# Reordering the work around a small attention and two mixing layers: old x and halo rows behind the heads, halves of the last value products sooner, a token's query on GpSimd

## The diff under test

- The first halves (the even head) of the last pair's products for groups 0 to 3 are issued in steps 58 to 60 instead of 61 and 62.
- The old x is put into its banks ahead of the last turn of the sums. The halo rows are normalised and turned behind the attention's own rows. The token's bias product takes the place of two warming matmuls ahead of the first ffn, and one warming matmul of the next two goes.
- In the attention among heads, the halo row and the token's projection come later on TensorE, the latter between the sums of tile 0 and tile 1. The token's query is summed by four halvings on GpSimd, and its bias is scaled on ScalarE, each on VectorE before. On VectorE, tile 0's maximum comes between the first and second product of tile 1, and tile 1's first value product, in two halves, comes ahead of the token's output. GpSimd starts its value product of tile 1 after VectorE's fold of tile 0.
- In the second ffn VectorE, not ScalarE, copies the halo column.

```diff
+EARLY_HALF = {0: 58, 1: 59, 2: 60, 3: 60}
...
-WARM_HEADS, WARM_PROJECTED, WARM_TURN, WARM_BIASED = 2, (2, 4), 1, 2
+WARM_HEADS, WARM_PROJECTED, WARM_TURN, WARM_BIASED = 2, 4, 1, 1
...
             at = first + (g if pair < PAIRS - 1 else g // 2)
             products.setdefault(at, []).append(("pv", pair, g))
+            if pair == PAIRS - 1 and g in EARLY_HALF:
+                products.setdefault(EARLY_HALF[g], []).append(("half", pair, g))
...
-            pool.wait_ge(t_dve, T_QUERY)
+            n = H * HD
+            pool.wait_ge(t_pool, T_DIAGONAL)
+            for step in range(3):
+                n //= 2
+                if step:
+                    pool.wait_ge(t_halved, step)
+                pool.tensor_tensor(t_prod[:, 0, 0:n], t_prod[:, 0, 0:n], t_prod[:, 0, n:2 * n], ALU.add).then_inc(t_halved, 1)
+            pool.wait_ge(t_halved, 3)
+            pool.tensor_tensor(t_q[:], t_prod[:, 0, 0:HD], t_prod[:, 0, HD:2 * HD], ALU.add).then_inc(t_halved, 1)
+            pool.wait_ge(t_halved, 4)
             pool.tensor_tensor(t_view(1), t_qkv[:, P:2 * P].rearrange("p (d g) -> p g d", g=H),
                                t_q[:].unsqueeze(1).to_broadcast([H, H, HD]), ALU.mult).then_inc(t_pool, 1)
...
             pool.wait_ge(t_act, T_EXP)
             pool.tensor_tensor(t_view(2), t_qkv[:, 2 * P:3 * P].rearrange("p (g d) -> p g d", d=HD),
                                t_e[:].unsqueeze(2).to_broadcast([H, H, HD]), ALU.mult).then_inc(t_pool, 1)
+            pool.wait_ge(hv_folded, 1)
             hv_last(1)
             head_sums(1)
...
-            copy_xTh(1)
             for t in range(QT):
                 act.wait_ge(rows_turned, nth(1, t))
                 act.activation(attnT[:, HALO + t * P:HALO + (t + 1) * P], turn_bank(t), ACT.Identity,
                                bias=col(BV)).then_inc(rows_copied, 1)
+            copy_xTh(1)
...
             def t_exp():
-                act.wait_ge(t_dve, T_BIAS)
+                act.wait_ge(t_dve, T_MAX)
+                act.activation(t_bias[:], t_max[:], ACT.Copy, scale=SCALE).then_inc(t_act, 1)
+                act.wait_ge(t_act, T_BIASED)
                 act.activation(t_e[:], t_s[:], ACT.Exp, scale=SCALE, bias=t_bias[:],
                                accum_out=t_den[:]).then_inc(t_act, 1)
...
-            copy_xTh(3)
...
-            halo_normal(1)
 
             dve.wait_ge(ring_taken, RING_AT["turn", turn] + 1)
             dve.wait_ge(attn_ready, QT * turn)
@@ -1086,6 +1101,7 @@
             dve.wait_ge(o_rden_ready, turn + 1)
             for q in range(QT):
                 dve.tensor_tensor(*divide_operands(turn, q), ALU.mult).then_inc(attn_ready, 1)
+            halo_normal(1)
...
+            def copy_xTh():
+
+                dve.wait_ge(rowh_turned, 3)
+                dve.tensor_scalar(xT[:, OWN0 - 1:OWN0], bank(5, CHUNK - HALO, CHUNK - HALO + 1), col(HAS_PREV), None,
+                                  ALU.mult).then_inc(xTh_last, 1)
...
-                for t in range(QT):
-                    copy_xT(f, t)
+                copy_xT(f, 0)
+                if f == 1:
+                    copy_xTh()
+                copy_xT(f, 1)
...
+            def qk_front(t):
                 dve.wait_ge(q_copied, t + 1)
                 dve.wait_ge(kv_copied, t + 1)
                 dve.tensor_tensor(*qk_operands(t, 0, QK_HALF), ALU.mult).then_inc(qk_first, 1)
+
+            def qk_rest(t):
...
             def v_first(t):
                 dve.wait_ge(he_ready, t + 1)
-                dve.tensor_tensor(*hv_operands(t, 0, HV_HALF), ALU.mult).then_inc(hv_first, 1)
+                for half in range(t + 1):
+                    n = HV_HALF // (t + 1)
+                    dve.tensor_tensor(*hv_operands(t, half * n, (half + 1) * n), ALU.mult).then_inc(hv_first, 1)
...
+            halo_normal(2)
+            qk_front(0)
+            qk_rest(0)
+            qk_front(1)
             below_max(0)
+            qk_rest(1)
             v_first(0)
             t_scores()
             below_max(1)
             v_rest(0)
+            v_first(1)
             t_output()
-            v_first(1)
             v_rest(1)
             head_quotients(0)
...
+            def product_e(pair, it, e):
 
                 g = group_of(it)
-                if it == 0 and pair == 0:
-
-                    pe.wait_ge(hp_ready, 1)
                 turn, at = turn_of(pair), VW * (pair - TURNS[turn_of(pair)][0])
                 first, last_pair = TURNS[turn][0], TURNS[turn][-1]
-                if it == 0 and pair == first and turn >= 2:
+                lead = STRIP * (2 * pair + e) - at
+                for k in range(2):
+                    s, t = 2 * e + k, 2 * g + k
+                    last = pe.matmul(acc_strips(turn)[STRIP * s:STRIP * (s + 1), :],
+                                     v32[:, t].rearrange("p h v -> p (h v)")[:, lead:lead + STRIP],
+                                     probs[:, pair % 2, e, t, :], start=(pair == first and it == 0),
+                                     stop=(pair == last_pair and it == GROUPS - 1))
+                return last
+
+            def product_half(pair, it):
+
+                pe.wait_ge(ring_taken, RING_AT["score", 2 * pair, it] + 1)
+                product_e(pair, it, 0)
+
+            def product_v(pair, it):
+
+                if it == 0 and pair == 0:
+
+                    pe.wait_ge(hp_ready, 1)
+                turn = turn_of(pair)
+                if it == 0 and pair == TURNS[turn][0] and turn >= 2:
                     pe.wait_ge(acc_copied, turn - 1)
                 pe.wait_ge(ring_taken, RING_AT["score", 2 * pair + 1, it] + 1)
-                for e in range(2):
-                    for k in range(2):
-                        s, t = 2 * e + k, 2 * g + k
-                        lead = STRIP * (2 * pair + e) - at
-                        last = pe.matmul(acc_strips(turn)[STRIP * s:STRIP * (s + 1), :],
-                                         v32[:, t].rearrange("p h v -> p (h v)")[:, lead:lead + STRIP],
-                                         probs[:, pair % 2, e, t, :], start=(pair == first and it == 0),
-                                         stop=(pair == last_pair and it == GROUPS - 1))
-                last.then_inc(pv_done, 1)
+                if not (pair == PAIRS - 1 and it in EARLY_HALF):
+                    product_e(pair, it, 0)
+                product_e(pair, it, 1).then_inc(pv_done, 1)
...
+                if o == ("turn", len(TURNS) - 1):
+                    pe.wait_ge(max_taken, MAX_ITEMS)
+                    pe.wait_ge(xb_ready, 1)
+                    for t in range(QT):
+                        take_x(t)
...
-            pe.wait_ge(max_taken, MAX_ITEMS)
+            keep_warm(WARM_HEADS)
+            pe.wait_ge(ring_taken, len(RING))
+            pe.wait_ge(attn_ready, QT * len(TURNS))
+            for t in range(QT):
+                turn_rows(attn, t)
             turn_halo(1)
-            keep_warm(WARM_HEADS)
-            pe.wait_ge(xb_ready, 1)
-            pe.wait_ge(ring_taken, len(RING))
-            for t in range(QT):
-                take_x(t, False)
-            pe.wait_ge(attn_ready, QT * len(TURNS))
-            for t in range(QT):
-                turn_rows(attn, t)
             for t in range(QT):
                 project(1, t, attnT[:, HALO + t * P:HALO + (t + 1) * P], late(WP))
             pe.wait_ge(w_mu_ready, 4)
             pe.wait_ge(xTh_ready, 1)
             receptance(OWN0 - 1, 1, psum[0:1, 5, 0:P]).then_inc(rh_ready, 1)
-            keep_warm(WARM_PROJECTED[0])
+            pe.matmul(psum[0:H, 7, 0:QKV], ident[:, 0:H], late(BQKV_ROW, 3), start=True, stop=False)
             first_half(0)
             pe.wait_ge(gateh_ready, 1)
             pe.matmul(psum[0:1, 5, P:2 * P], act2[:, HALO - 1:HALO], late(WVAL_T), start=True,
@@ -1626,7 +1662,6 @@
             for t in range(QT):
                 pe.wait_ge(gate_ready, nth(1, t))
                 pe.matmul(gate_bank(t, 0, QKV), ident, late(BQKV_ROW, 3), start=True, stop=False)
-            pe.matmul(psum[0:H, 7, 0:QKV], ident[:, 0:H], late(BQKV_ROW, 3), start=True, stop=False)
...
+            for t in range(QT):
+                take_x(t)
+                pe.matmul(x_bank(t), ident, late(BOUT_ROW), start=False, stop=False)
             turn_halo(2)
-            for t in range(QT):
-                take_x(t, False)
-                pe.matmul(x_bank(t), ident, late(BOUT_ROW), start=False, stop=False)
-            pe.wait_ge(xTh_ready, 2)
-            pe.matmul(psum[0:H, 7, 0:QKV], xT[:, OWN0 - 1:OWN0].to_broadcast([P, H]), late(WQKV, 3),
-                      start=False, stop=True).then_inc(qkv_ready, 1)
             for t in range(QT):
                 for d in range(QK_SLICES):
                     if d == 0:
@@ -1652,28 +1684,33 @@
                     last = pe.matmul(bank(t, 0, H * H), ident, prod[:, t, d * H * H:(d + 1) * H * H],
                                      start=(d == 0), stop=(d == QK_SLICES - 1))
```

(74 more changed lines are left out.)

## The computation

```python
x = x + attn_a(layernorm(x))   # 2048 tokens, 16 heads of 8, rotary q and k, softmax over all tokens
x = x + ffn(layernorm(x))
x = x + attn_b(layernorm(x))
x = x + ffn(layernorm(x))

def attn_b(x):                 # heads of ONE token attend to each other
    q, k, v = split(x @ W_qkv + b_qkv)             # each 16 heads x 8
    scores = einsum('bshd,bsgd->bshg', q, k) / sqrt(8)
    return einsum('bshg,bsgd->bshd', softmax(scores), v) @ W_out + b_out

def ffn(x):                    # needs each row and the row before it
    x_prev = shift down by one row
    r = sigmoid((mu_r * x + (1 - mu_r) * x_prev) @ W_r.T)
    k = relu((mu_k * x + (1 - mu_k) * x_prev) @ W_k.T) ** 2
    return r * (k @ W_v.T)
```

## Where the time went without the edit

| | before |
|---|---|
| time, median of 3 (us) | 168.27 (167.21 to 177.54) |
| time of the profiled execution (us) | 165.54 |
| its span, slowest core (us) | 163.7 |
| spans of the 8 cores (us) | 161.2 to 163.7 |
| TensorE busy | 147.4 us, 90% |
| VectorE busy | 127.4 us, 78% |
| ScalarE busy | 116.8 us, 71% |
| GpSimd busy | 65.4 us, 40% |

### Its profile

How to read it: one execution, slowest core, us unless ns; L and a number is a source line. 1 busy time by engine, 2 the same in 40 slices (tenths; PEclk the granted TensorE clock), 3 DMA queues, 4 the chain that set the end, 5 groups by cost and what they waited for, 6 DMA issues and landing times.

```text
span 163.7 us, 3588 instructions; the slowest of 8 cores (161.2 to 163.7 us)
## 1 busy us (share of the span) xinstructions
PE 147.4 (90%) x1320; PEld 71.2 (44%) x1320; DVE 127.4 (78%) x234; ACT 116.8 (71%) x245; POOL 65.4 (40%) x139
## 2 busy tenths in 40 slices
PE   7899987879999999999999999998968999868983
PEld 2355654223333343343333333332334747757842
DVE  6879867998889997989979999975035679896253
ACT  3488784479989997988988999989885754140161
POOL 8557959913523453266356621013000016680000
PEclk9999999999999999999999999999999999995699
DMA  5998025444334445222022100000000000000001
GB/s 150 246 315 258 18 69 154 93 60 71 62 56 68 64 68 211 24 28 20 5 28 24 22 7 0 6 0 2 4 0 0 4 0 0 0 0 0 0 4 32
DMA packets 5668, 8.90 MB, mean 54 GB/s; under 512 B 1982, under 2 KB 3152, under 8 KB 5648
## 3 DMA queue, kind: packets, MB, share of 16 engines
q1 hardware_dynamic: 3652, 7.09, 16.4%
q0 software_dynamic: 1568, 1.38, 7.6%
q10 hardware_dynamic: 432, 0.20, 0.5%
HBM read 5.59 MB, written 0.33 MB: 36 GB/s over the span
## 4 chain that ended last, share of the span: by engine, by line
PE 58%; ACT 14%; DVE 12%; POOL 8%; issue 5%; DVEq 0%; POOLq 0%
PE psum L1479 17%; PE psum L1459 11%; PE psum L1423 10%; ACT probs L797 6%; PE psum L1665 4%; ACT L659 2%; PE psum L1441 2%; POOL kst L416 2%; DVE v L974 2%; DVE probs L1177 1%; POOL k_parts L498 1%; POOL probs L494 1%; PE psum L1444 1%; PE psum L1585 1%; POOL probs L602 1%
## 5 line engine op out<-in xcount | busy, mean ns | idle before, releaser
L1026 DVE TENSOR_REDUCE mpart<-psum 128x1 f32<-128x1024 f32 x64 | 75.9, 1219 | 7.3 <-PE psum L1423 6.9
L797 ACT ACTIVATE probs<-psum 128x512 f32<-128x512 f32 x128 | 69.5, 595 | 7.2 <-PE psum L1459 4.5
L1479 PE MATMUL psum<-probs,v 128*32 128x256 f32 x512 | 40.0, 390 | 0.0
L1459 PE MATMUL psum<-qmx,kst 50*128 50x256 bf16 x256 | 25.0, 270 | 1.4 <-ACT probs L797 0.4
L1423 PE MATMUL psum<-kst,qst 50*128 50x512 bf16 x128 | 24.6, 386 | 0.3 <-ACT kst L702 0.2
L416 POOL DMA_DIRECT2D kst<-k_parts x42 | 24.4, 590 | 0.4 <-POOL k_parts L498 0.3
L549 POOL CAST nmax_p<-nmax 128x4 bf16<-128x4 f32 x16 | 3.2, 200 | 48.2 <-DVE nmax L1033 48.2
L1423 PEld LDWEIGHTS psum<-kst,qst 50*128 50x128 bf16 x128 | 6.1, 92 | 25.2 <-issue 21.5
L1479 PEld LDWEIGHTS psum<-probs,v 128*32 128x32 f32 x512 | 10.8, 108 | 12.6 <-issue 10.4
L1459 PEld LDWEIGHTS psum<-qmx,kst 50*128 50x128 bf16 x256 | 9.5, 93 | 12.0 <-ACT probs L797 6.0
L659 ACT ACT_TABLE_LOAD x8 | 10.3, 1283 | 2.3 <-issue 2.1
(11 more groups left out here) (218 smaller groups left out, 213.6 us busy)
## 6 DMA issues: line engine op xcount, KB each, us to landing
probs<-in_trig SPq DMA_DIRECT2D x4, 512.0 KB, 9.7
x<-in_x SPq DMA_DIRECT2D x4, 256.0 KB, 4.4
w_late<-in_w_late SPq DMA_DIRECT2D x1, 832.0 KB, 4.4
kst<-k_parts POOLq DMA_DIRECT2D x14, 48.0 KB, 2.7
kst<-k_parts SPq DMA_DIRECT2D x14, 48.0 KB
kst<-k_parts POOLq DMA_DIRECT2D x14, 32.0 KB, 2.7
kst<-k_parts SPq DMA_DIRECT2D x14, 32.0 KB
qst<-q_scratch SPq DMA_DIRECT2D x2, 168.0 KB
```

What stands on the lines that cost most here:

```text
L797: act.activation(probs[:, (h // 2) % 2, h % 2, KT_ITEM * g:KT_ITEM * (g + 1), :].rearrange("p t n -> p (t n)"), bank(n % SLOTS), ACT.Exp, ...
L1026: dve.tensor_reduce(mpart[:, h % 2, r % QT, r // QT:r // QT + 1], max_banks(i), AX_X, ALU.max).then_inc(max_taken, 1)
L1459: last = pe.matmul(bank((first + half) % SLOTS)[:, k * OWN:(k + 1) * OWN], kst[a:b, h, t * P:(t + 1) * P], qmx[a:b, h % 2, :], start=True, ...
L1479: last = pe.matmul(acc_strips(turn)[STRIP * s:STRIP * (s + 1), :], v32[:, t].rearrange("p h v -> p (h v)")[:, lead:lead + STRIP], probs[:, ...
```

## Expected

The slowest core's own chain was taken to set the time, since cores exchange no data. Terms of 0.3 + 0.3 + 0.6 + 1.1 + 0.4 = 2.7 us, taken off 168.27 us, gave 165.5 us, range 163.8 to 167.3.

## Timing with the edit

New time over old: 0.970, so faster.

| | before | after |
|---|---|---|
| ratio of the times, with 95% interval | | 0.970 [0.960, 0.980] |
| executions the ratio uses (us) | 167.21, 168.27 | 162.34, 162.62, 163.24 |
| time of the profiled execution (us) | 165.54 | 162.62 |
| its span, slowest core (us) | 163.7 | 160.8 |
| spans of the 8 cores (us) | 161.2 to 163.7 | 159.5 to 160.8 |

The change makes the kernel faster by 3%, or 5.0 us between the means of the executions above. The ratio leaves out two of five executions after (174.69 and 174.95 us), in which two cores of one die had a mean clock of 0.83, and one of three before (177.54 us). A second comparison of the same two kernels on another chip gave 0.986 [0.977, 0.995], so the size is known to about a per cent; that it is faster is not in doubt.

A forecast was written before the change was run, and what follows sets the result against it.

The forecast's parts named there:

- The time was read from an undisturbed core: Whole kernel: the slowest core's own chain sets the time; read on core 3, whose matmuls kept the full clock.
- Earlier halves of the last value products: End of the heads: half of four groups' last products leaves the final three steps; two lose their excess, about 0.3 us.
- the forecast's four terms: Behind the heads: rows after the heads 0.3, first mixing 0.6, attention among heads 1.1, last mixing 0.4 us.
- Old x and halo rows behind the heads: Rows after the heads: x's copy moves under VectorE's copy of the sums, halo rows go behind; 0.3 us net.
- The token's bias product out of the first mixing's end: First mixing: bias product and one of two warming products leave the chain; start possible about 0.6 us sooner.
- The attention among heads: Attention among heads: tile 1's first product no longer stands behind the token's output; put at 1.1 us.
- the fold may be shorter: Attention among heads: tile 0's fold, 1.59 us beside GpSimd's work, may be shorter; no gain stated.
- The wait of VectorE for the token's scores: Attention among heads: token's matmul, four GpSimd halvings and its product make VectorE wait about 0.5 us.
- the loss of 3 us by GpSimd's halvings: Attention among heads: halvings, later tile 0 products and fold wait hold VectorE back 3 us; time stays about 168.5 us.
- The halo column on VectorE in the last mixing: Last mixing: the halo column's copy leaves ScalarE for VectorE, which is ready 0.4 us sooner.

## Afterwards

### Why the prediction was wrong

The forecast was 165.5 us with a range of 163.8 to 167.3, faster but most likely by less than 2%. The kernel took 162.3 to 163.2 us, 3% less than before.

The main cause of the measured outcome has two parts of about equal size: a shorter chain of work, and a TensorE clock that no longer falls to half. From VectorE's copy of the last sums to its last sum of x ("behind the heads") the chain is 2.37 us shorter on every undisturbed core, that is, one that keeps its clock there (37.91 to 35.54 us). The heads take 0.77 us back, so 1.60 us remain. The clock fell on some cores before, among the value sums (TensorE's additions of the products of weights and v in the attention among heads), and falls there on none of the sixteen profiled cores after. With six matmuls of no use in TensorE's gaps there and nothing else changed, the kernel before took 0.990 [0.982, 0.998] of its time, about 1.7 us less, while its undisturbed cores kept their 37.91 us.

The sum closes on the one chip that measured the clock's part. The kernel after with whole products in the heads' last steps keeps the 2.37 us and loses nothing in the heads; 2.37 and 1.7 us make 4.1 us, and it took 4.0 us less than the kernel before there (0.976 [0.968, 0.984], so 2.7 to 5.3 us by the interval). For the change as a whole 1.60 and 1.7 us make 3.3 us, or 2.0%. On the two chips where it was timed it gained 5.0 us (3.0%, from two executions before and three after) and 3.1 us (1.4 to 1.9%). The clock's part was not measured on these two. By difference it would be 3.4 us and 0.7 to 1.5 us, which is an estimate.

One order on VectorE carries most of both parts. With tile 1's first value product (weights times v) put back behind the token's output, the kernel after took 1.005 [1.001, 1.010] of the time before: undisturbed cores took 37.32 us behind the heads, and the clock of six of eight profiled cores fell.

**The time was read from an undisturbed core: this step failed.** The forecast took core 3, whose clock was whole, and set core 1, which ran at 0.50 from 147.8 to 154.5 us and needed 40.76 us behind the heads in place of 37.91, aside. In the profiled execution the two tied at 163.7 us, which hid what that leaves out. The time is that of the slowest core, and on one chip, in 11 of 12 executions of the kernel before, the slowest core had a mean clock of 0.993 or less. A change that closes TensorE's gaps wins what the disturbed cores lost there, about 1.7 us, which was no term of the sum. Cores with a mean clock of 0.992 or below went from 47 of 96 and 13 of 72 in the kernel before (two chips) to 1 of 24 and 1 of 32 in the kernel after. The sum had also been taken off 168.27 us, where the executions of the ratio have a mean of 167.7; that is 0.5 us of the miss.

**Earlier halves of the last value products, forecast as 0.3 us won: wrong in sign.** They cost 0.77 us, in the kernel after and added alone to the kernel before (7.65 against 6.88 us over the last steps). Two groups of products take 1.07 us with 16 matmuls, and 1.06 us with the 8 that are left when the first halves are gone. The four 32-row strips of the output run side by side; a half leaves two of them empty and is not shorter. The Trainium skill, "TensorE: Matmul & The Clock Gate", Part 3, The mechanism, says the same: tiles at different positions overlap, and a set of them spans hardly more than one matmul. By that rule, the trace agrees. The forecast had taken a half to be half the work.

**Behind the heads the forecast's four terms make 2.4 us, and 2.37 us were measured; that the sum fits is luck.** One term was right, one measured half of its forecast and one half as much again, and the largest came about in another way.

**Old x and halo rows behind the heads, forecast as 0.3 us: right.** The stretch from the copy of the sums to the first statistics went from 3.87 to 3.56 us.

**The token's bias product out of the first mixing's end, forecast as 0.6 us: half of it.** The stretch from the second sum of x to the first product of q and k went from 4.15 to 3.83 us. TensorE started the projection 0.44 us sooner, counted from the second sum of x. Then VectorE was late: it came to the first product of q and k from the halo row's normalisation, started at 134.69 and 0.33 us long, at 134.96, though ScalarE had delivered by 134.72.

**The attention among heads, forecast as 1.1 us: 0.97 us, but not for the reason given.** The forecast gave about 1.0 us to tile 1's first product ahead of the token's output. Made alone, that order shortened the attention by 0.05 us: tile 0's fold still took 1.59 us, TensorE still waited 1.51 us for it, and then had its own work without a gap up to the end. With the rest of the change in place, undoing it cost 1.78 us, as GpSimd's token product comes later there. So the order keeps the later GpSimd work from holding up the chain, and most of the gain comes with the fold, which went from 1.59 to 0.69 us; TensorE went on 1.34 us sooner than before, counted from the copy of the last sums (0.62 us of it from the stretches ahead). The forecast had said only that the fold may be shorter. It is, because GpSimd's product comes 0.71 us behind the fold's end in place of beside it. GpSimd was busy until then, so its new wait for the fold wasn't what held it; the token's later projection and the halvings were. No run has the shorter fold by itself. The Trainium skill, "SBUF — State Buffer", SBUF: two separate sides, has VectorE with two SBUF inputs and a GpSimd operation that reads SBUF take turns on a shared port pair; the trace agrees in that the fold took 1.59 us with GpSimd's 1.15 us product beside it, and 0.69 us alone. The wait of VectorE for the token's scores came as forecast (0.53 us against 0.5), and the loss of 3 us by GpSimd's halvings, named as the other side, did not come.

**The halo column on VectorE in the last mixing, forecast as 0.4 us: nearly 0.6.** The stretch from the statistics of the second mixing to the last sum of x went from 6.24 to 5.46 us. Of these 0.78 us, 0.20 belong to the order on VectorE, which gave them alone (6.04 us), mostly by bringing the statistics of the two tiles from 0.60 to 0.43 us apart. For the halo column 0.58 us remain. TensorE's first product there follows the rows' transposition by 0.84 us (153.46 to 154.30), where it took 1.49 us while ScalarE's table load, its warming activation and the copy stood in between (155.16 to 156.65, core 0). The rows that the forecast named for its 0.4 us show the warming activation only, and no row of VectorE.

### What to carry to other kernels

Read the granted clock of every core before choosing the core to reason from: when the slowest core is slow by its clock, a change is worth what it does to TensorE's gaps beside what it does to the chain, and a few matmuls without a use in those gaps show how much. Here matmuls that filled two of the four 32-row strips were as long as those that filled all four, so splitting a product by strips moved no time and added some. Pieces of a reordering on several engines should be priced together: here one swap was worth 0.25 us behind the heads alone and 1.78 us in company.

### What was not expected of the hardware

The drop of TensorE's clock to half came on some cores and not on others of one execution, with the same program and gaps alike to 0.1 us. Among the value sums it lasted 3 to 10 us and cost the core 1.5 to 3.5 us. In the profiled executions it came there on 9 of 24 cores of the three kernels that leave two gaps: the kernel before (gaps of 1.5 and 0.5 us), the same with the early halves, and the kernel after with tile 1's first value product put back behind the token's output (1.1 and 1.6 us with 1.1 us of work between them). It came on none of 40 cores where one of the gaps was closed or both were filled: the kernel after, twice; the same without the early halves; the kernel before with that product ahead of the token's output, whose gap of 1.5 us has 5 us of dense work behind it; and the kernel before with the unused matmuls. Over all counted executions, on one chip, the share of cores with a mean clock of 0.992 or below was 47 of 96 before, 29 of 48 with the product put back, 4 of 32 with the product ahead alone, and 3 of 32 with the unused matmuls. These counts also take in drops elsewhere: single profiled cores lost their clock at 22 to 30 us and at 124 to 129 us.
